# The output projection ahead of the value product within a step of the attention

### Which function is being tuned?

```python
def attn(hidden_states, w_q, w_k, w_v, w_o):      # xn, the normed input
    q = (hidden_states @ w_q).reshape(B, S, Hkv, g, D)
    k = (hidden_states @ w_k).reshape(B, S, Hkv, D)
    v = (hidden_states @ w_v).reshape(B, S, Hkv, D)
    scores = jnp.einsum('bqhgd,bkhd->bhgqk', q, k) * scale
    scores = jnp.where(causal, scores, -jnp.inf)
    probs = jax.nn.softmax(scores.astype(jnp.float32), axis=-1).astype(q.dtype)
    attn = jnp.einsum('bhgqk,bkhd->bqhgd', probs, v)
    return attn.reshape(B, S, Hq * D) @ w_o
...
x = x + attn(xn, ...) + ffn(xn, ...)
```

### What does the change do?

Within a step the output projection is issued after the query projection and before the value product, which comes last. The waits within both functions are as before.

```diff
                 if q_turn(n) is not None:
                     fill_q(q_turn(n))
+                if is_step(n - 3):
+                    fill_out(n - 3)
                 g, at = next_group(n)
                 if is_step(n - 1):
                     if at == Q_TURN + 1:
...
                     fill_o(n - 1)
-                if is_step(n - 3):
-                    fill_out(n - 3)
                 if at in (Q_TURN, Q_SPREAD, O_TURN, O_SPREAD):
                     pe.wait_ge(o_ready, n - 1)
```

### What did one profiled run look like?

How to read it: one execution, slowest core, us unless ns; L and a number is a source line. 1 busy time by engine, 2 the same in 40 slices (tenths; PEclk the granted TensorE clock), 3 DMA queues, 4 the chain that set the end, 5 groups by cost and what they waited for, 6 DMA issues and landing times.

```text
span 1371.5 us, 23474 instructions
## 1 busy us (share of the span) xinstructions
PE 1339.4 (98%) x7847; PEld 689.1 (50%) x7847; DVE 1028.5 (75%) x3038; ACT 861.3 (63%) x2063; POOL 342.0 (25%) x307
## 2 busy tenths in 40 slices
PE   5999999999999999999999999999999999999998
PEld 2554444554454555555555555455555555555544
DVE  7678743333889878888789897879778787877774
ACT  5562535554776767676766667676767676767663
POOL 2155612331042503151314232232303030303000
PEclk9999999999999999999999999999999999999999
DMA  6895256652667666676767675747565656655657
GB/s 225 274 291 185 95 157 211 203 175 67 139 130 146 138 119 138 126 160 119 149 106 157 125 162 100 153 100 160 107 146 114 116 115 124 129 114 105 115 110 206
DMA packets 428118, 199.22 MB, mean 145 GB/s; under 512 B 369184, under 2 KB 385568, under 8 KB 427872
## 3 DMA queue, kind: packets, MB, share of 16 engines
q1 hardware_dynamic: 422320, 179.11, 56.8%
q0 software_dynamic: 5680, 18.62, 5.1%
HBM read 78.40 MB, written 35.39 MB: 83 GB/s over the span
## 4 chain that ended last, share of the span: by engine, by line
PE 85%; DVE 11%; DMA 1%; ACT 1%; issue 1%; SPq 1%; DVEq 0%
PE gen L1302 29%; PE sco L1302 22%; PE outb L1302 14%; PE att L1515 12%; PE sco L1331 4%; DVE low_half L1247 3%; DVE high_half L1207 2%; PE gen L1331 1%; DVE cmax L1144 1%; DVE acc L1238 1%; PE att L1391 1%; DVE low_half L1225 1%; ACT high_half L807 1%; DVE low_half L1220 1%; DMA yrows<-high_half 1%
## 5 line engine op out<-in xcount | busy, mean ns | idle before, releaser
L807 ACT ACTIVATE high_half<-high_half,negmax,score_scale 128x160 f32<-128x160 f32 (+15 forms) x512 | 307.3, 601 | 193.1 <-DVE negmax L1213 193.0
L1207 DVE CUSTOM_DVE_ANT_0 high_half<-sco,causal 128x160 f32<-128x160 f32 (+15 forms) x512 | 197.7, 437 | 163.0 <-PE sco L1302 162.4
L835 ACT ACTIVATE low_half<-high_half,rinv 128x160 f16<-128x160 f32 (+15 forms) x512 | 224.7, 510 | 97.5 <-DVE rinv L1267 96.5
L1247 DVE SCALAR_TENSOR_TENSOR low_half<-high_half,rinv,low_half 128x32 f16<-128x32 f32 (+12 forms) x608 | 275.5, 516 | 0.0
L1302 PE MATMUL gen<-xt,high_half 128*128 128x512 f16 x1116 | 255.9, 379 | 0.0
L534 POOL TENSOR_SCALAR high_half<-high_half,cscale 128x512 f32<-128x512 f32 x64 | 100.3, 1567 | 554.5 <-ACT high_half L779 282.0
L1302 PE MATMUL gen<-high_half,low_half 128*128 128x512 f16 x1020 | 233.9, 379 | 0.0
L1515 PE MATMUL att<-low_half,high_half 128*128 128x512 f16 (+2 forms) x1344 | 210.2, 304 | 2.7 <-DMA high_half<-vrows 2.7
L1302 PE MATMUL sco<-high_half,low_half 128*128 128x32 f16 (+15 forms) x1536 | 201.8, 279 | 7.3 <-DVE rowmax L1207 7.2
L1515 PEld LDWEIGHTS att<-low_half,high_half 128*128 128x128 f16 x1344 | 126.5, 98 | 106.0 <-issue 4.4
L1302 PEld LDWEIGHTS gen<-xt,high_half 128*128 128x128 f16 x1116 | 108.1, 98 | 118.8
(11 more groups left out here) (155 smaller groups left out, 1415.8 us busy)
## 6 DMA issues: line engine op xcount, KB each, us to landing
yrows<-high_half SPq DMA_DIRECT2D x39, 256.0 KB, 2.8
vrows<-high_half SPq DMA_DIRECT2D x32, 256.0 KB, 3.3
krows<-high_half SPq DMA_DIRECT2D x32, 256.0 KB, 2.2
high_half<-in_L_attn_w_q_dram SPq DMA_DIRECT2D x32, 256.0 KB, 3.4
high_half<-krows SPq DMA_DIRECT2D x32, 256.0 KB, 3.1
high_half<-vrows SPq DMA_DIRECT2D x32, 256.0 KB, 3.4
high_half<-in_L_attn_w_o_dram SPq DMA_DIRECT2D x32, 256.0 KB, 3.5
low_half<-in_L_ffn_W_e_dram SPq DMA_DIRECT2D x6, 1024.0 KB, 8.0
```

What stands on the lines that cost most here:

```text
L807: last = act.activation(row, row, ACT.Exp, bias=negmax[:, i, c:c + 1], scale=score_scale[:, (it // B) % 2:(it // B) % 2 + 1], accum_out=ro ...
L835: last = act.activation(ps_split[i][:, HI, c, 0:w], pr[i][:, at:at + w], ACT.Copy, scale=rinv[:, i, c:c + 1])
L1207: ins = dve.tensor_tensor_reduce(pr[i][:, a:a + w], sco[score_bank(f)][:, at:at + w], causal[:, S - w:S], 1.0, LOWEST, ALU.add, ALU.max, r ...
L1247: return dve.scalar_tensor_tensor(out=dst, in0=pr[i][:, at + src:at + src + n], scalar=rinv[:, i, c:c + 1], in1=p[:, HI, c, src:src + n], ...
```

### What were the times without the change?

| what | value |
|---|---|
| median of 3 runs | 1373.35 us |
| the profiled execution: time, span | 1373.35 us, 1371.5 us |
| TensorE matmuls busy | 1339.4 us (98%) |
| VectorE, ScalarE busy | 1028.5 us (75%), 861.3 us (63%) |
| chain that ended last | TensorE 85%, VectorE 11% |
| a group of 12 products of 512 columns in the chain | 2.59 us |
| from 420 to 1340 us, TensorE's score products waited for VectorE (masking) | 5.7 us, 6 times |
| in the same stretch, TensorE's output projection waited for VectorE (line 1220) | 1.2 us, once |

### What was expected?

The prediction took TensorE to bound the kernel in the attention. It summed 5 to 9 us lost and 2 us gained, some loss falling into existing waits, to about +3.5 us: 1376.8 us, range 1371.5 to 1382 us.

### What happened to the run time?

The kernel needs nearly the same time, 0.3% more.

The kernel with the change took 1376.97 us (median of 13 runs, 1374.6 to 1380.93) against 1373.15 us for the kernel before in the same comparison (13 runs, 1371.0 to 1376.94): a ratio of 1.003, 95% interval 1.002 to 1.004. It is slower by 3.8 us. The forecast was 1376.8 us.

The account below looks back on a forecast made before the run.

Parts of the forecast that it names:

- TensorE sets the time, so only its waits count: Whole attention: TensorE, busy 98% of the span, bounds the kernel; only late projection operands cost, only former value-product waits gain.
- counted nothing for ScalarE: ScalarE's eviction of the value product comes up to 2.6 us later, priced at nothing because ScalarE idles before its next reads.
- The idle time of 2.2 to 2.4 us: ScalarE's claimed idle time before its next reads in most steps, taken to absorb the later eviction.
- 14 scale steps at 0.3 to 0.5 us, 4 to 6 us in all: Steps where VectorE works out new weight scales: the projection waits for the line 1220 subtraction, 4 to 6 us lost.
- About as many steps behind a slow small operation, 1 to 3 us: Steps like the one whose small VectorE operation took 1.21 us: projection late by 0.1 to 0.25 us, 1 to 3 us lost.
- 2 us gained at the end: Near the end a ready projection of 2.59 us fills the value product's 2.69 us wait; less another wait's growth, 2 us gained.
- another wait: Near the end another projection already waits 1.24 us for the line 1220 subtraction; coming earlier, it waits about 0.5 us more.
- waits that TensorE had anyway: TensorE's waits for VectorE, 5.7 us in all, into which some of the 5 to 9 us loss may fall.

### Why was the prediction right, and which term of it was not?

The main cause of the slowdown: in the 14 steps in which VectorE takes over new weight scales, the output projection now meets its bank still occupied, because VectorE makes the low half of the queries, which empties it, behind the scale work, and TensorE stands still. Call the middle of the attention what lies between TensorE's scores of tile 4 and those of tile 122 of the 128 tiles, and its end what follows. With the projection ahead in these 14 steps alone the kernel took 1377.09 us against 1373.68, and in its trace the middle of the attention was 4.7 us longer. With the full change and only the low half of the queries moved ahead of the scale work on VectorE, the kernel took 1372.65 us, and the stalls of these steps were gone.

**TensorE sets the time, so only its waits count: right in the middle, not the whole of it at the end.** TensorE was busy 98% before and after. The forecast counted nothing for ScalarE, whose eviction of the value product comes later. ScalarE's waits ahead of these evictions grew from 37.7 to 278.2 us in total (its waits for VectorE's row maxima fell from 193.1 to 57.9 us), and that cost nothing: with the projection ahead in all but the scale steps and the last ones, every step of the middle outside four places was as long as before to 0.12 us. The idle time of 2.2 to 2.4 us that the forecast gave ScalarE in most steps was that of the stretch it had read: in the whole attention the waits of over 0.1 us had a median of 2.7 us ahead of the exponentials and 0.7 us ahead of the high halves of the probabilities. At the end the clock counted too, as told below.

**14 scale steps at 0.3 to 0.5 us, 4 to 6 us in all: right in the sum, a little high for each.** The low half of the queries ended at 906.71 where the value product had started at 906.45. Measured were 0.41 us in the seven steps for the scales of a query half and 0.22 us in six of those for an output half, in which VectorE has fewer small operations; one of these lost 0.49 us. 7 x 0.41 + 6 x 0.22 + 0.49 is 4.7 us, which is what the trace with these steps alone shows. (14 times 0.3 to 0.5 would be 4.2 to 7 us, so the forecast's own upper end was short.)

**About as many steps behind a slow small operation, 1 to 3 us: the total fits, the count and the size do not.** This is the step that failed. The forecast took the 1.21 us of a small VectorE operation (line 1213, the scaled row maxima) as belonging to its step, and priced about 14 such steps at 0.1 to 0.25 us (its rows, 922.54 against 922.52 and 0.2 us for the weight load, give 0.02 to 0.22). The duration does not belong to the step: in the trace after, the same operation of that step took 0.23 us, the low half ended at 924.92, and the projection started at 925.88 without a wait. Over the whole kernel, operations of line 1213 that took more than 0.5 us fell from 13 to 2. These two, of 1.18 and 1.19 us, stand in the steps at 413 and 610 us, which lost 0.4 us each: the mechanism was the one forecast, in two steps instead of fourteen. The rest of the loss came from the very first output projection, which the forecast did not have: the low half ended there at 357.97, the projection started at 358.08, TensorE lost 1.8 us from group to group, and 1.3 us of that came back because the next scores waited less for VectorE, which leaves 0.5 us. That the total came out at 1.3 us, inside the forecast's 1 to 3, was luck. In all the middle lost 5.9 us, 4.7 of them in the scale steps.

**2 us gained at the end: right in kind, too small, and half of it from a cause that the forecast did not have.** A projection whose operands are ready now runs while the value product waits for its value rows. With the change in the last steps alone the kernel took 1370.0 us against 1373.68, 3.7 us faster; in the traces the end is 3.1 us shorter. By waits the forecast was too high: it had 2.59 us of the wait of 2.69 us filled, against 0.5 us more at another wait. That other wait grew as said, from 1.24 to 1.74 us, but of the 2.69 us 0.35 were left and a new wait of 0.40 us appeared, so the waits fell from 3.9 to 2.5 us, by 1.4 us. The other 1.65 us are the clock: behind the wait of 2.69 us the value product ran at a granted clock of 0.50 (1.2 GHz) and took 3.60 us; with the change it ran at 1.00 (2.4 GHz) and took 1.95 us. 1.4 and 1.65 make the 3.1 us.

The clock went with the wait in all six traces. In the kernel before TensorE had just stood still for 2.69 us, with only the scale steps changed for 2.10 us, and with all but the scale steps and the last ones changed for 2.10 us, and in each of them the clock fell to 0.50 behind it. In the three others TensorE never stood still at the end for more than 1.74 us at once, and the clock stayed at 1.00 up to its last matmul. No run changed the clock by itself, so that the wait brings it down is argued from these traces and not shown apart.

**The sum.** Forecast +3.5 us, measured +3.8 us (1376.97 against 1373.15 us). The forecast came to 3.5 from 5 to 9 lost and 2 gained by letting some of the loss fall into waits that TensorE had anyway, so its net loss was 5.5 us. In the traces the net loss is 5.9 us, with 1.3 us fallen into such waits at the first projection, and the gain is 3.1 us: +5.9 - 3.1 = +2.8 us. That the measured difference comes closer to the forecast than that is luck. The three parts timed singly add up to 3.4 - 3.7 + 2.6 = +2.3 us.

Part of the measured +3.8 us goes with the clock of single runs. The runs of the kernel after fall into two clumps: eight from 1374.6 to 1377.7 us, all with a mean granted clock of 1.000, and five from 1379.4 to 1380.9 us, at 0.998 or 0.999. Of the 33 runs of the kernel before, 13 had a mean clock of 1.000 and a median of 1372.9 us, and 12 had 0.997 or 0.998 and a median of 1377.0 us. Runs at 1.000 alone give 1375.8 against 1372.9 us, +2.9 us, close to the +2.8 us of the traces, though the two sets come from two comparisons. What stays open is where the slower runs lose their time: the profiled execution after is of the lower clump. The stretch at 0.50 in the trace before cost 1.65 us, and the medians of the two clumps lie 4.9 us apart (1375.8 and 1380.6 us), so one such stretch alone would not do.

### What carries over to other kernels?

When two groups of work are swapped on the engine that bounds the kernel, ask for each of them which operand it now needs sooner, and look for the rare steps in which the producing engine has something extra to do: here 14 of 128 steps held 4.7 of the 5.9 us lost. If such a step exists, try the producing operation ahead of the extra work: here the 14 steps were then as long as before the change to 0.1 us (4.3 us back between the full change at 1376.97 us and this version at 1372.65 us, each measured in its own comparison). And a swap can be good at the end of a kernel, where transfers are waited for, and bad in its middle: here the end alone gave 3.7 us. A long wait of TensorE can cost more than itself; look at the granted clock behind it before you price it (here 1.65 us behind a wait of 2.69 us).

### What did the runs show of the hardware?

Small VectorE operations can stand still until GpSimd has finished a tensor operation with two inputs. In the timeline of before and then of after:

```profile
920.74 1.21 DVE L1213 TENSOR_SCALAR negmax<-rowmax,neg_score_scale 128x4 f32<-128x4 f32 x1
920.76 1.16 POOL L537 TENSOR_TENSOR high_half<-high_half 128x512 f16<-128x512 f32 x1
```

```profile
414.08 1.27 POOL L613 TENSOR_TENSOR acc<-acc,high_half 128x512 f32<-128x512 f32 x1
414.21 1.18 DVE L1213 TENSOR_SCALAR negmax<-rowmax,neg_score_scale 128x4 f32<-128x4 f32 x1
415.31 0.68 DVE L1220 TENSOR_TENSOR low_half<-outb,low_half 128x512 f16<-128x512 f32 x1
416.13 2.10 PE L1302 MATMUL outb<-high_half,low_half 128*128 128x512 f16 x9 [0.26 <-DVE low_half L1220]
```

The same operation takes 0.23 us when GpSimd is idle. The held ones end within 0.05 us of the end of the GpSimd operation (921.95 and 921.92; 415.39 and 415.35). Before, 40 operations of lines 1213, 1252 and 1253 took over 0.5 us; 38 of them overlapped GpSimd's line 537 and 2 its line 613, both with two inputs. After, there were only 17 (13 and 4). Not every such meeting holds: in the trace before, a copy of line 1252 that started at 914.32, 0.01 us behind an operation of line 537, took 0.16 us, and two copies within GpSimd's one-input operation of line 534 took 0.17 us each. VectorE's busy time fell from 1028.5 to 1016.8 us. The order on TensorE moved GpSimd's work against VectorE's, so a long duration of a small operation says where GpSimd happens to be and must not be carried over to a kernel with another order. The second list is how one of the two unforeseen steps arises: held on line 1213, the low half comes late, and TensorE waits 0.26 us.

The Trainium skill says in "SBUF — State Buffer", section "SBUF: two separate sides", that the port pair that VectorE and GpSimd share is "an exclusive lock, not a bandwidth split". The ends within 0.05 us of each other agree with it. Which of two operations is held the rows do not settle: at 920.74 VectorE's starts 0.02 us ahead of GpSimd's and is still the one that takes longer.
